# Attention with the scores laid out by key, the row maximum found in a score pass of its own

## The edit

The minimum is now found in a score pass with one product (no correction), per 512-column piece: `tensor_reduce` where the bias is constant, the bias-adding reduction elsewhere. The four minima of 128 queries go to DRAM and come back as one row of an operand (`QB`, row 64, against a row of -1 in `KB`), so that the second score product, with keys on partitions, subtracts them. VectorE adds the near bias to this block where it varies; ScalarE takes the exponential of the block twice, as float32 (`probs`) and as the high part (`pt_hi`); VectorE makes the low part; GpSimd adds the blocks of a group up (`acc`). TensorE sums `acc` over partitions, and the reciprocals go through DRAM to a spread tile that GpSimd multiplies the output with. The orders are now lists of places for each engine (`ORDER`), `scores`, `by_key`, `pv` and others, instead of one list of times. The weights of a turn are loaded in three parts, and the bias has a second, mirrored copy in DRAM, built by one more product and one more store ahead of the attention.

```diff
+PBUFS = 4
+BANKS = 3
+ORDER = {
+    "pe": {
...
+        "scores": [-3, 1, 4, 9, 11, 14, 15, 20, 28, 29, 31, 37, 40, 43, 46, 51, 52, 59, 60, 65, 66, 71, 76, 78, 84,
+            85, 88, 95, 96, 100, 109, 110, 113, 118, 119, 124, 125, 128, 131, 138, 145, 147, 151, 156, 161, 162,
+            167, 168],
...
+        "by_key": [32, 38, 39, 45, 50, 53, 55, 61, 63, 67, 70, 74, 77, 81, 83, 90, 94, 99, 101, 104, 106, 107, 111,
+            114, 120, 127, 129, 130, 137, 140, 142, 143, 148, 153, 154, 157, 164, 171, 172, 176, 180, 185, 189, 190,
+            192, 195, 197, 200],
...
-        scores = [ctx.enter_context(nc.psum_tensor(f"scores{i}", [P, SEQ], F32)) for i in range(2)]
-        turned = [ctx.enter_context(nc.psum_tensor(f"turned{i}", [P, CH], F32)) for i in range(2)]
+        scores = [ctx.enter_context(nc.psum_tensor(f"scores{i}", [P, CH], F32)) for i in range(BANKS)]
+        ring = [ctx.enter_context(nc.psum_tensor(f"by_key{i}", [P, CH], F32)) for i in range(BANKS)]
...
+            def put_low(it, G, b, turn):
...
+                sp.dma_start(low_rows[4 * G * P:4 * (G + 1) * P].rearrange("(r p) -> p r", p=P),
+                             low[:, 4 * G:4 * G + 4], allow_slow_non_contiguous=True).then_inc(s_put, 16)
...
+            def put_recip(it, G, b, turn):
...
+                sp.dma_start(recip_rows[4 * G * P:4 * (G + 1) * P].rearrange("(r p) -> p r", p=P),
+                             recip[:, 4 * G:4 * G + 4], allow_slow_non_contiguous=True).then_inc(s_rp, 16)
...
+            def spread(it, G, b, turn):
...
+                sp.dma_start(rsum[G % 2][:], recip_rows[4 * G * P:4 * (G + 1) * P].rearrange(
+                    "(o n) -> o n", o=1).broadcast_to([DH, CH])).then_inc(s_rb, 16)
...
+            def row(it, G, b, turn):
...
+                sp.dma_start(QB[G // 4][(G // 2) % 2][SHIFT:SHIFT + 1, G % 2 * CH:(G % 2 + 1) * CH].bitcast(F32),
+                             low_rows[4 * G * P:4 * (G + 1) * P].rearrange("(o n) -> o n", o=1)).then_inc(s_row, 16)
...
-            def scale(it, n, b, k):
...
-                nc.gpsimd.tensor_scalar(rows[:], rows[:], recip[:, n:n + 1], 1.0, ALU.mult,
-                                        ALU.mult).then_inc(s_nm, 1)
+            def add(it, m, b, k):
...
+                nc.gpsimd.tensor_tensor(acc[G % 2][:, cols], acc[G % 2][:, cols], probs_of(m)[:, cols],
+                                        ALU.add).then_inc(s_acc, 1)
+            def scale(it, G, b, k):
...
+                nc.gpsimd.tensor_tensor(o_t[j][h * DH:(h + 1) * DH, g * CH:(g + 1) * CH], o_lo[g][:], rsum[g][:],
+                                        ALU.mult).then_inc(s_os, 1)
...
-                width = (i + 1) * P
-                for c in range(0, width, CH):
-                    cols = slice(c, c + max(2 * P, min(CH, width - c)))
-                    pe.matmul(scores[n % 2][:, cols], q, K_hi[j][h][:, cols], start=True, stop=False)
-                    last = pe.matmul(scores[n % 2][:, cols], q, K_lo[j][h][:, cols], start=False, stop=True)
-                last.then_inc(s_sr, 1)
-            def turn_probs(it, m, b, k):
+                keys = piece_cols(p)
+                pe.matmul(scores[p % BANKS][:, 0:keys.stop - keys.start], QA[j][h][:, i * P:(i + 1) * P],
+                          KA[j][h][:, keys], start=True, stop=True).then_inc(s_sr, 1)
...
+            def by_key(it, m, b, k):
...
+                if j == 0:
+                    pe.wait_ge(s_row, at_dma(it, G))
+                bank_free(it, "by_key", m)
...
+                pe.matmul(bank_of("by_key", m)[:, cols], KA[pair][h][:, keys], QA[pair][h][:, q], start=True, stop=False)
+                pe.matmul(bank_of("by_key", m)[:, cols], KB[pair][h][0:SHIFT + 1, keys], QB[pair][h][0:SHIFT + 1, q],
+                          start=False, stop=True).then_inc(s_st, 1)
...
-                for r in range(max(0, j - 4 * (G % 2)), 4):
-                    last = pe.transpose(turned[m % 2][:, r * P:(r + 1) * P],
-                                        probs[G % 2][r][:, j * P:(j + 1) * P], ident[:])
-                last.then_inc(s_tr, 1)
+            def sum_of(it, G, b, k):
...
+                for r in range(4):
+                    last = pe.matmul(bank_of("sum", G)[:, r:r + 1], acc[G % 2][:, r * P:(r + 1) * P], ones[:],
+                                     start=True, stop=True)
...
-                nc.scalar.activation(probs[g][r][:], scores[n % 2][:, 0:width], ACT.Exp, bias=low[:, n:n + 1],
-                                     scale=-1.0, accum_out=total[:, n:n + 1]).then_inc(s_exp, 1)
-            def high(it, m, b, k):
...
-                nc.scalar.copy(hi[:, cols], turned[m % 2][:, out]).then_inc(s_th, 1)
+                nc.scalar.activation(probs_of(m)[:, cols], bank_of("by_key", m)[:, cols], ACT.Exp,
+                                     scale=-1.0).then_inc(s_exp, 1)
+                act.wait_ge(s_pv, at_pv(it, m) - PTS)
+                nc.scalar.activation(pt_hi[m % PTS][:, cols], bank_of("by_key", m)[:, cols], ACT.Exp,
+                                     scale=-1.0).then_inc(s_th, 1)
...
-                nc.vector.reciprocal(recip[:, n:n + 1], total[:, n:n + 1]).then_inc(s_rc, 1)
+                if far:
+                    nc.vector.tensor_reduce(low_far[:, n:n + 1], cols, AX.X, ALU.min).then_inc(s_low, 1)
+                else:
+                    nc.vector.tensor_tensor_reduce(cols, cols, near[n // NB][:, CH - width:], 1.0, 3.0e38, ALU.add,
+                                                   ALU.min, low[:, n:n + 1]).then_inc(s_low, 1)
...
+            def add_near(it, m, b, k):
...
+                at, part = near_cols(m)
+                cols = bank_of("by_key", m)[:, at]
+                nc.vector.tensor_tensor(cols, cols, near_t[G // 2][:, part], ALU.add).then_inc(s_nb, 1)
+            def lo(it, m, b, k):
...
+                nc.vector.tensor_tensor(pt_lo[m % PTS][:, cols], probs_of(m)[:, cols], pt_hi[m % PTS][:, cols].bitcast(F32),
+                                        ALU.subtract).then_inc(s_tl, 1)
```

More of the change, by code:

```diff
@@ L282, in _ @@
             sp.wait_ge(s_bc, 1)
-            sp.dma_start(bias_rows[0:NH * P * BIAS_W].rearrange("(h p m) -> h p m", h=NH, p=P),
-                         row_of_head[:, :].unsqueeze(1).broadcast_to([NH, P, BIAS_W])).then_inc(s_bs, 16)
+            for way in range(2):
+                sp.dma_start(bias_rows[way * NH * P * BIAS_W:(way + 1) * NH * P * BIAS_W].rearrange(
+                    "(h p m) -> h p m", h=NH, p=P),
+                             row_of_head[:, way * BIAS_W:(way + 1) * BIAS_W].unsqueeze(1).broadcast_to(
+                                 [NH, P, BIAS_W])).then_inc(s_bs, 16)
             sp.wait_ge(s_set, 4)
@@ L953, in attention @@
         w_lo = sb("w_lo", [P, DK, WCOLS], F32R)
[L954 to L962, removed]
@@ L963, in attention @@
-        MOVES = 9
+        w_raw = sb("w_raw", [P, DK, 2 * P])
+        wo = [w_raw[:, j, :] for j in range(BODY)]
+        near = [sb(f"near{n}", [P, CH]) for n in range(HEADS)]
+        near_t = [sb(f"near_t{n}", [P, NEAR]) for n in range(HEADS)]
+        QA = [[sb(f"q_a{j}{h}", [P, SEQ], F32R) for h in range(2)] for j in range(BODY)]
+        QB = [[sb(f"q_b{j}{h}", [P, SEQ], F32R) for h in range(2)] for j in range(BODY)]
+        KA = [[sb(f"k_a{j}{h}", [P, SEQ], F32R) for h in range(2)] for j in range(BODY)]
@@ L964, in attention @@
+        KB = [[sb(f"k_b{j}{h}", [P, SEQ], F32R) for h in range(2)] for j in range(BODY)]
+        SHIFT = DH
+        MOVES = (6, 2, 1)
         V = [sb(f"v{j}", [P, NB, 2, 2, DH], F32R) for j in range(BODY)]
         v_stage = sb("v_stage", [P, NB, 2, DH])
-        probs = [[sb(f"probs{g}{r}", [P, (4 * g + r + 1) * P]) for r in range(4)] for g in range(2)]
+        probs = [sb(f"probs{i}", [P, CH]) for i in range(PBUFS)]
+        acc = [sb(f"acc{g}", [P, CH]) for g in range(2)]
         pt_hi = [sb(f"pt_hi{i}", [P, CH], F32R) for i in range(PTS)]
@@ L1004, in attention @@
         s_low = sem("low_ready")
+        s_put = sem("low_stored")
+        s_row = sem("low_in_row")
+        s_st = sem("scores_by_key_ready")
+        s_nb = sem("near_bias_added")
         s_exp = sem("probs_ready")
[L1006 to L1010, removed]
+        s_th = sem("probs_high_ready")
+        s_tl = sem("probs_low_ready")
+        s_acc = sem("probs_added")
+        s_sm = sem("sums_ready")
         s_pv = sem("pv_done")
         s_ol = sem("out_low_ready")
-        s_os = sem("out_sum_ready")
+        s_oa = sem("out_added")
+        s_rc = sem("recip_ready")
+        s_rp = sem("recip_stored")
+        s_rb = sem("recip_spread")
+        s_os = sem("out_scaled")
         TURNS = NPAIR // BODY
@@ L1021, in attention, with row_of, piece_cols @@
         first_of = [chunks.index((G, 0)) for G in range(GROUPS)]
+        last_of = [first_of[G] + 4 * (G % 2) + 3 for G in range(GROUPS)]
+        def row_of(m):
+            G, j = chunks[m]
+            return j - 4 * (G % 2)
```

(209 more changed lines are left out.)

249 lines of the change are left out of this document (162 added, 87 removed).

## The computation

```python
def attention(x, Wq, Wk, Wv, Wo, rel_emb):       # x: layernorm of 4 x 1024 x 256
    q, k, v = (heads(x @ W.T) for W in (Wq, Wk, Wv))   # 4 x 16 x 1024 x 64
    attn = einsum('bhtd,bhsd->bhts', q, k) * 64 ** -0.5
    attn = attn + rel_emb[bucket(t - s)].transpose(2, 0, 1)   # constant from distance 128 on
    attn = where(s > t, -inf, attn)
    attn = softmax(attn, -1)
    return joined(einsum('bhts,bhsd->bhtd', attn, v)) @ Wo.T
```

## Baseline

| | before |
|---|---|
| median of two runs | 2273.87 us |
| the profiled execution | 2274.72 us, span 2272.9 us |
| busy share of the span: TensorE, VectorE, ScalarE, GpSimd | 84%, 64%, 57%, 33% |
| mean granted TensorE clock | 0.932 |
| first and last start of the minimum (attention) | 362.8 and 1790.4 us |

### Its profile

The page is one execution under the profiler, slowest core; times in us unless marked ns, Lnnn a source line. Parts: engine busy times, 40 slices in busy tenths (PEclk is TensorE's granted clock), DMA queues, the critical chain, the costliest instruction groups (busy, mean ns, idle before and its releaser), DMA issues. The chain is left out here.

```text
span 2272.9 us, 40834 instructions
## 1 busy us (share of the span) xinstructions
PE 1916.3 (84%) x10708; PEld 1588.8 (70%) x10709; DVE 1464.4 (64%) x3489; ACT 1291.9 (57%) x2927; POOL 746.4 (33%) x900
## 2 busy tenths in 40 slices
PE   7999746899989888989889988998999852999991
PEld 5677535777778777777777777777777622888881
DVE  5899834677788767778777778777877661222222
ACT  5877514667767657667666666666766520333330
POOL 1677722333332323333323333333233124000005
PEclk9999869899999999999999999999999975999996
DMA  8300004223322422233223322332242005332225
GB/s 187 101 1 1 1 20 94 64 66 76 79 70 49 102 62 63 65 79 75 71 49 89 84 51 66 70 84 71 49 102 54 1 15 190 123 127 88 86 88 157
DMA packets 87745, 168.82 MB, mean 74 GB/s; under 512 B 18903, under 2 KB 62712, under 8 KB 86264
## 3 DMA queue, kind: packets, MB, share of 16 engines
q1 hardware_dynamic: 73096, 152.83, 27.0%
q0 software_dynamic: 3072, 8.39, 1.1%
q10 hardware_dynamic: 11376, 5.41, 0.9%
HBM read 134.21 MB, written 21.89 MB: 69 GB/s over the span
## 5 line engine op out<-in xcount | busy, mean ns | idle before, releaser
L1199 POOL TENSOR_SCALAR probs<-probs,recip 128x128 f32<-128x128 f32 (+7 forms) x512 | 383.4, 751 | 942.4 <-DVE recip L1429 941.6
L1337 ACT ACTIVATE probs<-scores,low 128x128 f32<-128x128 f32 (+7 forms) x512 | 381.7, 746 | 137.8 <-DVE low L1424 73.3
L1345 ACT CAST pt_hi<-turned 128x512 fp32r<-128x512 f32 (+2 forms) x640 | 333.4, 521 | 134.2 <-PE turned L1262 122.3
L1424 DVE CUSTOM_DVE_ANT_0 scores<-scores,near 128x128 f32<-128x128 f32 (+7 forms) x512 | 390.3, 762 | 21.2 <-PE scores L1252 10.8
L1434 DVE TENSOR_TENSOR pt_lo<-turned,pt_hi 128x512 fp32r<-128x512 f32 (+2 forms) x640 | 384.5, 607 | 19.5 <-ACT pt_hi L1345 16.8
L1262 PE MATMUL turned<-ident,probs 128*128 128x128 f32 x2304 | 387.2, 277 | 5.9 <-DVE pt_lo L1434 5.6
L1281 PE MATMUL outs<-pt_hi,v 128*128 128x512 f32 (+2 forms) x640 | 287.3, 449 | 87.5 <-DVE o_t L1440 59.9
L1262 PEld LDWEIGHTS turned<-ident,probs 128*128 128x128 f32 x2304 | 287.8, 143 | 59.3 <-DVE pt_lo L1434 17.4
L1251 PE MATMUL scores<-k_hi,q 128*128 128x512 f32 (+2 forms) x768 | 286.3, 373 | 26.8 <-issue 17.6
L1252 PE MATMUL scores<-k_lo,q 128*128 128x512 f32 (+2 forms) x768 | 265.8, 354 | 0.0
L1282 PE MATMUL outs<-pt_lo,v 128*128 128x512 f32 (+2 forms) x640 | 237.9, 372 | 0.0
(11 more groups left out here) (253 smaller groups left out, 3708.9 us busy)
## 6 DMA issues: line engine op xcount, KB each, us to landing
weights<-in_w_moe SPq DMA_DIRECT2D x41, 2048.0 KB
k_hi<-k_hi SPq DMA_DIRECT2D x96, 256.0 KB, 2.9
k_lo<-k_lo SPq DMA_DIRECT2D x96, 256.0 KB, 4.3
w_raw<-in_w_qkv SPq DMA_DIRECT2D x16, 768.0 KB, 4.3
near<-bias_rows SPq DMA_DIRECT2D x64, 128.0 KB, 2.1
q_swap<-q SPq DMA_DIRECT2D x32, 256.0 KB, 5.0
q<-q SPq DMA_DIRECT2D x32, 256.0 KB, 4.2
q<-q_swap SPq DMA_DIRECT2D x32, 256.0 KB, 2.9
```

Of the source, the lines that this page charges most:

```text
L1199: nc.gpsimd.tensor_scalar(rows[:], rows[:], recip[:, n:n + 1], 1.0, ALU.mult, ALU.mult).then_inc(s_nm, 1)
L1337: nc.scalar.activation(probs[g][r][:], scores[n % 2][:, 0:width], ACT.Exp, bias=low[:, n:n + 1], scale=-1.0, accum_out=total[:, n:n + 1]). ...
L1345: nc.scalar.copy(hi[:, cols], turned[m % 2][:, out]).then_inc(s_th, 1)
L1424: nc.vector.tensor_tensor_reduce(cols, cols, near[n // NB][:, SEQ - width:], 1.0, 3.0e38, ALU.add, ALU.min, low[:, n:n + 1]).then_inc(s_lo ...
```

## Measured

Change in run time: +63.4%.

The changed kernel takes 3715.26 us (median of two runs, 3714.95 to 3715.56) against 2273.87 us: a ratio of 1.634, with a 95% interval of 1.627 to 1.641. It is slower by 1441 us.

What follows compares the result with a forecast made beforehand. TensorE and VectorE, both above 80% busy and feeding each other in order through three banks, were taken to bound it; half of TensorE's 105 us saving, 55 us, was counted, giving 2220 us, range 2115 to 2325.

Steps and rivals of the forecast that it cites:

- the minimum's road: Attention, through two dependent transfers, one landing in 2.1 us or more: strongest way to a loss, to about 2330 us.
- the 64 odd groups: Attention: their scores end only 6 to 8 us ahead of the products by key; each might stall TensorE by 2 us.
- TensorE's sum: Attention: 2304 turns (207 us) and padding (29 us) go, a score pass (132 us) comes; TensorE loses about 105 of 1290 us.
- ScalarE and GpSimd have room for their new work: Attention: ScalarE takes a second exponential in place of the copy, GpSimd sums in place of scaling; both have room.
- 1180 us or more: VectorE's busy time in the attention, from some 1075 us, as much as TensorE then has.
- the second addition of the bias: VectorE, on 1920 of the 4608 columns that the minimum reads: at least 163 us more work.

## Review

### Why the prediction was wrong

**The main cause.** The kernel went from 2273.9 to 3715.3 us because it makes 16 stores of 2 KB a turn, eight of minima and eight of reciprocals, each as 512 runs of 4 bytes, and the sync engine, which issues every transfer of the stage in one order, waits for them to land: 9.46 us for one that was read singly, 1404 us in all. TensorE stood 733 us for the minima and GpSimd 1013 us for the reciprocals. With both stores as 128 runs of 16 bytes, all else the same, the kernel took 2617.4 us: 1098 of the 1441 us come back with the longer runs. With neither road through DRAM, the stores, the loads and the waits on them left out, it took 2464.1 us. The Trainium skill, "DMA: Bandwidth & Descriptors", section "Rules for kernel authors", says of a non-contiguous last dimension: "Lowers to one descriptor per element." This agrees with the trace: 98,304 packets fewer for 256 stores is 384 fewer for each, 512 down to 128.

**The step that failed first: the price of the minimum's road.** The prediction named the minima's way through DRAM as the strongest way to a loss, but took 2.1 us, a load of 128 KB, as the price of a transfer, let only the 64 odd groups stall, by 2 us each, and came to 2330 us (2220 and 64 x 2 are 2348). That allows 128 us of stalls; TensorE stood 733 us for this row. The store of 2 KB took 9.46 us up to the issue of the load behind it, over four times as long as that load, since it is cut into 512 pieces; in 128 pieces its median from issue to landing was 2.1 us, the price that was taken. With the minima alone in longer runs the kernel took 3237.5 us. The price was not the only miss: without either road the 2464.1 us still lie above the predicted range, which ended at 2325 us.

**A road was left out.** The prediction followed the minima through DRAM and not the reciprocals. With the reciprocals alone in longer runs the kernel took 3278.1 us, almost the same gain. They wait in the same queue: TensorE's wait for the minima fell from 733 to 471 us by it, with the minima's store as it was. And they are needed sooner than they seem: GpSimd's sums stand behind its scaling, and ScalarE's exponentials behind the sums, a wait that fell from 241 to 66 us. The engine that issues transfers was never counted as an engine. Its waits for 16 slow stores are 88 us of each turn, nearly as long as a whole turn of the kernel before (90 us), and its other transfers come on top.

**TensorE's sum missed a term.** The prediction let TensorE win 105 us, mainly as probabilities are no longer turned. It left out the products that sum over partitions, 512 of one column each, which the trace shows as two records each. TensorE's timeline of the changed kernel:

```profile
1568.56 1.00 PE L1529 MATMUL by_key<-ones,acc 128*128 128x1 f32 x8
1569.42 0.48 PE L1495 MATMUL scores<-k_a,q_a 128*128 128x512 f32 x1
```

The eight records, four products, hold it from 1568.56 to 1569.42, 0.86 us; another eight, in a stretch at a granted clock of 1.00, took 0.92 us. So 128 such sets are about 110 us by estimate: the whole gain. With neither road through DRAM and GpSimd's sums cut to one column, TensorE was busy for 1385 us at a granted clock of 0.91, where it was 1297 at 0.96 before; busy time times clock, as an estimate of its work, is 1260 against 1245. That it would have less to do was wrong.

**That ScalarE and GpSimd have room for their new work held for ScalarE only.** ScalarE fell from 967 to 885 us of busy time. GpSimd had room for its sums, but VectorE paid for them. VectorE was given 1180 us or more; it took 1372, and 1452 with neither road. Its low part (the probabilities less their high part) now reads both its operands from the memory that GpSimd sums in. At 512 columns it took 0.67 us while GpSimd stood still and 1.47 us when it began inside a sum. With neither road, GpSimd's sums cut to one column took the kernel from 2464.1 to 2350.8 us. No wait of ScalarE for a sum is left in the run before the cut, so the gain came by way of VectorE, whose busy time fell from 1452 to 1285 us. With the roads in place the same cut took the kernel from 3715.3 to 3523.0 us; there a part can have come another way, as TensorE's one-column products waited 83 us for the sums and only 8 us after it. The Trainium skill, "SBUF — State Buffer", section "SBUF: two separate sides", calls the port pair that the two engines share an exclusive lock, taken also by a VectorE operation with two inputs there against a GpSimd operation that reads there; the trace agrees: the slow one ended 0.55 us after the sum, somewhat less than the 0.67 us of a free run of it.

**The clock was not in the sum.** TensorE's granted clock in the attention fell from 0.96 to 0.71. After 8.7 us of doing nothing TensorE came back at 0.50 (1.2 GHz), and a 512-column product took 0.43 us of it in place of 0.23. With neither road the clock is back at 0.89, so most of the fall goes with the waits and is part of the 1251 us that leaving the roads out brought; how much of them it is wasn't tested alone.

**What stays open.** 75 us of loss are left with neither road and sums of one column. TensorE's busy time, 88 us above that of before, and VectorE's, 203 us above, make this plausible (the second addition of the bias alone took VectorE 215 us in the changed kernel, where the prediction had 163 as the least), but no run took either away, nor was the new order of work tried alone. How the reciprocals' 437 us divide between the queue and GpSimd's order is open too. The parts don't add up exactly either, as the two gains from the sums (113 and 192 us) show.

### What to carry to other kernels

Price a transfer by the number of its contiguous runs, not by its bytes, and read that number off the access pattern. Count the engine that issues transfers as an engine: every wait for a landing stands in its order. For a value that seems to be needed late, look at both orders it stands in: what is queued behind its transfer, and what its reader has to do behind it. When work is moved to an idle engine, ask which memory its operands share with the busy one; and count the small products too: four products of one column held TensorE here for 0.86 us.

### What the runs showed of the hardware that was not expected

- A store of 2 KB took 9.46 us in 512 runs of 4 bytes and 1.58 us in 128 runs of 16 bytes (one of each, read from the issue to the issue of the load that waits for it).
- A VectorE operation of 512 columns went from 0.67 to 1.47 us beside a GpSimd sum; before the change, with one operand read from the memory that TensorE writes to, it took 687 ns on average beside GpSimd's scaling.
- A float32 product with one column, two records in the trace, held TensorE for about 0.21 us, nearly as long as a 512-column product of the faster type (0.23 us).
